# Eight and six matmuls in one step in place of four, four, three and three: the feed-forward steps of a planned TensorE queue

## The chip, the cores and the metric

One core of one Trainium2 chip runs the whole program. Its engines (PE is TensorE, DVE is VectorE, ACT is ScalarE, POOL is GpSimd, SP is SyncE) each follow a queue of their own and meet by semaphores. The metric is the time of one execution on the device in microseconds (us), median of the runs.

## The reference

The input x is 2048 tokens of 256 features. It is normalised (`xn`), and three things are added:

```python
xn = _layernorm(x)
x = x + attention(xn) + ffn(xn)
# attention: 16 query heads of 16 features, 4 key/value heads, rotary positions, causal softmax
attn = jnp.einsum('bikgd,bjkd->bkgij', qg, k) * scale
attn = jnp.where(causal, attn, finfo.min)
p = jax.nn.softmax(attn)
out = jnp.einsum('bkgij,bjkd->bikgd', p, v).reshape(b, t, H * D) @ Wo
# ffn: 8 experts of width 176 (top 2 of a softmax router), and a shared expert of width 704
h = silu(x @ w_gate[e]) * (x @ w_up[e])          # every expert, every token
moe_out = sum over e of combine[e] * (h @ w_down[e])
shared = (silu(x @ sw_gate) * (x @ sw_up)) @ sw_down
return moe_out + shared * sigmoid(x @ shared_gate_w)
```

Attention is computed in bf16, the feed-forward part (FFN) in float32.

## The kernel before

A prologue (some 80 us) normalises, makes queries, keys and values, routes the tokens, and splits the FFN weights into a high and a low part. Then a hardware loop runs one body twice (two *turns*, `TURNS = 2`), and an epilogue projects and adds.

**A turn's attention.** It takes two key/value groups, thus 8 blocks of 512 queries (`BLOCKS`), each with 4 query heads. For each block, *score* steps multiply queries by keys into one of two PSUM banks (`ps_m`, L1119, and for a diagonal tile a second matmul that adds the mask, L1122), and DVE takes the row maxima (*max*, L962). When a block has all maxima, they are turned (*turn_max*, *join*). Then *escore* steps (L1145) compute the transposed scores into one of two banks `ps_e`, ACT takes the exponential into `prob` (*exp*, L736), POOL cuts the diagonal (*causal*), and for every four of them a *values* step (L1162) multiplies by the values. The scores of block b+1 run in the same stretch as the escores of block b (`AHEAD = 1`). A turn has 320 score, 320 escore and 80 values steps.

**A turn's FFN.** The 17 slices (`FT`) of 128 hidden features and 4 chunks (`CPB`) of 256 tokens make 68 *tiles*. All weights are two float32 parts, so on PE a tile is

- *gate*: 4 matmuls (2 halves of the features, 2 parts of the weights) into half a bank of `ps_gu` (L1192), then *up*: 4 more into its other half;
- ACT *tanh* (L750), DVE *silu* (L1010), POOL *weigh* (L658), DVE *hidden* (L1018), ACT *high* (L758), POOL *low* (L664): one instruction of 256 columns each;
- *down*: 3 matmuls for the first 128 tokens into `ps_d` (L1209), then *rest*: 3 for the other 128.

`ps_gu` has two banks (`GU_BANKS`), a bank is freed by *hidden*; `h_hi` and `h_lo` are rings of three (`F_RING`), freed when *rest* is done. *tanh* waits for `gu_full`, which the last matmul of *up* signals; *high* waits for `dn_done`, which the last of *rest* signals. On PE, *gate* waits for `h_ok` and *down* for `lo_ok`; *up* and *rest* wait for nothing.

**The order.** `plan_body()` writes the order of all steps when the program is built. It plays the turn through with a length for each step (`length`), one clock for each engine, and a handover time, in units of its own: a score of 512 columns has length 512, a max of 512 columns 1440, an exp 1144, a values step 662, gate and up 1045 each, down and rest 785 each. At each point it takes the step with the smallest `order`: the time at which it could start, and for two kinds a correction:

```python
            order = start
            if kind in FFN_KINDS:
                order += FFN_BIAS * (pe_ffn / sums[1] - pe_attention / sums[0]) + FFN_LATE
            if kind == "score":
                ahead = pe_done["score"] / pe_all["score"] - pe_done["escore"] / pe_all["escore"]
                order += SCORE_BIAS * ahead - SCORE_FIRST
```

Here `FFN_BIAS = 900`, `FFN_LATE = 200`, `SCORE_BIAS = 1650`, `SCORE_FIRST = 360`; `pe_ffn / sums[1]` is the share of the FFN's PE length that is placed, `pe_attention / sums[0]` that of the attention. Each engine then carries out its own steps in that order and no other.

Of the kernel before, what the change touches and what calls it, by code (L numbers as in the profile page):

```python
# [7 lines left out]
P = 128  # L8
# [8 lines left out]
KT = HID // P  # L17
# [10 lines left out]
FT = ET + ST  # L28
SUB = 256
CHUNKS = T // SUB  # L30
CPB = CHUNKS // TURNS
# [3 lines left out]
M_BANKS, E_BANKS, GU_BANKS = 2, 2, 2  # L35
# [7 lines left out]
F_RING = 3  # L43
# [33 lines left out]
def plan_body():  # L77
# [28 lines left out]
    def length(step):  # L106
        kind = step[0]
        if kind in ("score", "max"):
            w = width(step[2], step[3])
            diag = P if step[3] == BLOCKS[step[1]][1] else 0  # L110
            return w + diag if kind == "score" else 160 + 2.5 * w
        if kind in ("escore", "exp"):
            w = BLK - first_query(step[1], step[2])
            return w if kind == "escore" else 120 + 2.0 * w
        if kind == "values":
            return 150 + BLK - first_query(step[1], step[2])
        return {"negate": 1100, "causal": 1500, "turn_max": 512, "join": 820, "out": 1150, "turn_out": 1040,
                "divide": 2400, "gate": 1045, "up": 1045, "tanh": 640, "silu": 810, "weigh": 1650, "hidden": 810,
                "high": 740, "low": 1650, "down": 785, "rest": 785, "chunk_out": 1150}[kind]


    maxima, probs = [], []
    for b, (_, qb) in enumerate(BLOCKS):
# [3 lines left out]
            probs += [("escore", b, j, h) for h in range(GROUP)]  # L127
    tiles = [(c, t) for c in range(CPB) for t in range(FT)]
    blocks = range(len(BLOCKS))
    FFN_KINDS = ("gate", "up", "down", "rest")  # L130
    streams = {
        "score": ("pe", maxima), "turn_max": ("pe", [("turn_max", b) for b in blocks]),
        "escore": ("pe", probs), "values": ("pe", [("values", b, j) for b in blocks for j in range(key_tiles(b))]),
        "causal": ("pool", [("causal", b, j) for b in blocks for j in range(key_tiles(b)) if on_diagonal(b, j)]),
        "turn_out": ("pe", [("turn_out", b) for b in blocks]),
        "exp": ("act", [("exp", *s[1:]) for s in probs]), "out": ("act", [("out", b) for b in blocks]),
        "gate": ("pe", [("gate", *s) for s in tiles]), "up": ("pe", [("up", *s) for s in tiles]),
        "rest": ("pe", [("rest", *s) for s in tiles]), "tanh": ("act", [("tanh", *s) for s in tiles]),
        "silu": ("dve", [("silu", *s) for s in tiles]), "weigh": ("pool", [("weigh", *s) for s in tiles]),
        "hidden": ("dve", [("hidden", *s) for s in tiles]), "high": ("act", [("high", *s) for s in tiles]),  # L140
        "low": ("pool", [("low", *s) for s in tiles]), "down": ("pe", [("down", *s) for s in tiles]),
# [12 lines left out]
    def needs(kind, n, step):  # L154

        def of(other, m):
            return [streams[other][1][m]] if m >= 0 else []
        if kind == "turn_max":
            return [("negate", step[1])] + of("out", step[1] - QTE_RING)
        if kind == "score":  # L160
            return of("turn_max", step[1] - AHEAD)
        if kind == "escore":
            return of("exp", n - E_BANKS) + ([("join", step[1])] if step[2] == 0 else [])
        if kind == "exp":
            return of("escore", n) + of("values", n // GROUP - P_RING // GROUP)
        if kind == "values":
            masked = [("causal", *step[1:])] if on_diagonal(*step[1:]) else []
            return of("exp", GROUP * n + GROUP - 1) + masked + (of("out", step[1] - 1) if step[2] == 0 else [])
        if kind == "out":
            return [("values", step[1], key_tiles(step[1]) - 1)] + ([("divide", step[1] - 1)] if step[1] else [])  # L170
        if kind == "causal":
            return [("exp", *step[1:], GROUP - 1)]
        if kind == "turn_out":
            return of("out", n)
        if kind == "chunk_out":
            return [("rest", step[1], FT - 1)]
        return {"gate": lambda: of("hidden", n - GU_BANKS), "up": lambda: of("gate", n),
                "rest": lambda: of("down", n), "tanh": lambda: of("up", n),
                "silu": lambda: of("tanh", n), "weigh": lambda: of("silu", n),
                "hidden": lambda: of("weigh", n) + of("low", n - 2),  # L180
                "high": lambda: of("hidden", n) + of("rest", n - F_RING), "low": lambda: of("high", n),
                "down": lambda: of("low", n) + (of("chunk_out", step[1] - 1) if step[2] == 0 else [])}[kind]()

    while True:
        best = None
        for kind, (engine, queue) in streams.items():
            n = at[kind]
            if n == len(queue):
                continue
            step = queue[n]  # L190
# [8 lines left out]
            start = max(clock[engine], ready)  # L199
# [9 lines left out]
        if emptied < len(slots):  # L209
            step = slots[emptied]  # L210
            source = {"max": "score", "join": "turn_max", "divide": "turn_out"}[step[0]]
            start = max(clock["dve"], done[(source, *step[1:])])
# [4 lines left out]
        _, start, kind, engine, step, from_slot = best  # L217
# [3 lines left out]
        if from_slot:  # L221
            emptied += 1
            slots_done.append(done[step])
            if kind == "max" and step[2:] == (TPB * (BLOCKS[step[1]][1] + 1) - 1, BLOCKS[step[1]][1], GROUP - 1):
                step = ("negate", step[1])
# [15 lines left out]
def build(nc, a, out):  # L241
# [7 lines left out]
    n_tiles = CPB * FT  # L249
# [14 lines left out]
    with ExitStack() as ctx:  # L264
# [775 lines left out]
        def _(pe):  # L1040
# [65 lines left out]
            with pe.Fori(0, TURNS) as turn:  # L1106
                n_m = n_x = n_v = 0
                for step in steps:
# [58 lines left out]
                    if step[0] == "turn_out":  # L1167
# [6 lines left out]
                                              ident_f[:, :])  # L1174
                        mm.then_inc(m_full, 1)
                        n_m += 1
                    if step[0] in ("gate", "up"):
                        _, c, t = step
                        tile = c * FT + t
                        g = 0 if step[0] == "gate" else 1  # L1180
                        if g == 0 and t == 0:

                            if c == 0:
                                pe.wait_ge(s_lo, n_pieces - len(BY_DVE))
                                pe.wait_ge(s_lo_v, len(BY_DVE))
                            pe.wait_ge(st_x[c % 2], turn * (16 * CPB // 2) + 16 * (c // 2 + 1))
                        if g == 0:

                            pe.wait_ge(h_ok, turn * n_tiles + tile + 1)
                        for k in range(KT):  # L1190
                            for half_w in range(2):
                                mm = pe.matmul(ps_gu[:, tile % GU_BANKS, g, :], w_gu[half_w][:, k, g, t, :],  # L1192
                                               x_c[:, c % 2, k, :], start=(k == 0 and half_w == 0),
                                               stop=(k == KT - 1 and half_w == 1))
                        if g == 1:
                            mm.then_inc(gu_full, 1)
                    if step[0] in ("down", "rest"):
                        _, c, t = step
                        tile = c * FT + t
                        m = 0 if step[0] == "down" else 1  # L1200
                        if m == 0:

                            pe.wait_ge(lo_ok, turn * n_tiles + tile + 2 + 1)
                            if t == 0:

                                pe.wait_ge(d_copied, turn * CPB + c + 1)
                        tokens = slice(m * P, (m + 1) * P)
                        for n, (hp, wp) in enumerate(((h_hi, 0), (h_hi, 1), (h_lo, 0))):
                            mm = pe.matmul(ps_d[:, m, :], hp[:, tile % F_RING, tokens], w_dn[wp][:, t, :],  # L1209
                                           start=(t == 0 and m == 0 and n == 0), stop=(t == FT - 1 and n == 2),  # L1210
                                           skip_group_check=True)
                        if m == 1:
                            mm.then_inc(dn_done, 1)


            def turn(n):
# [105 lines left out]
```

## Time and profile before

| what | value |
|---|---|
| time, median of 3 runs | 691.39 us (690.18 to 691.68) |
| span of the profiled execution, first to last instruction | 686.6 us |
| PE busy | 610.5 us, 89% of the span |
| DVE busy | 556.0 us, 81% |
| ACT busy | 456.1 us, 66% |
| POOL busy | 283.2 us, 41% |
| first turn, second turn | about 82 to 370 us, about 372 to 667 us |

The page gives no other time for the profiled execution than its span; the median lies 4.8 us above the span. A matmul's record lasts longer than the time by which it holds up the next one (its end is modelled), so PE's rate is to be read from the distance between starts.

### The profile page before, as it was taken

The numbers are of one execution on the slowest core, as the hardware profiler recorded it, in microseconds if no ns is written. First come the engines' busy times: TensorE is split into PE (matmuls) and PEld (weight loads), VectorE is DVE, ScalarE is ACT, GpSimd is POOL, SyncE is SP. The second block draws the span as 40 slices with busy tenths as digits, with TensorE's granted clock in tenths as the row PEclk, the third lists the DMA queues.
The fourth block names the chain that finished last, engine by engine and source line by source line (L and its number), as shares of the span: only waits on it lengthen the run. The fifth ranks groups of instructions, "written<-read, shape, count | busy, mean of one in ns | idle before, by whom it ended". The sixth has DMA issues, their size and how long they took to land.

```text
span 686.6 us, 16340 instructions
## 1 busy us (share of the span) xinstructions
PE 610.5 (89%) x4344; PEld 426.0 (62%) x4418; DVE 556.0 (81%) x1231; ACT 456.1 (66%) x1000; POOL 283.2 (41%) x367
## 2 busy tenths in 40 slices
PE   3451699999999999999997999999999999999983
PEld 1221478757755586666775688568555676666772
DVE  6999699989989999898522999999898989896224
ACT  3564153485488848888883543873888668888873
POOL 2586255424513253233362555235223442323562
PEclk9785799999999999999998999999999999999996
DMA  8636510100000000300002001000100001100027
GB/s 256 197 115 207 157 25 1 32 17 1 1 32 2 18 2 1 70 1 18 1 2 83 8 2 33 16 2 1 32 1 17 2 2 45 27 13 5 2 75 249
DMA packets 32944, 30.44 MB, mean 44 GB/s; under 512 B 13488, under 2 KB 26176, under 8 KB 32848
## 3 DMA queue, kind: packets, MB, share of 16 engines
q1 hardware_dynamic: 31712, 24.92, 12.1%
q0 software_dynamic: 1136, 4.39, 2.3%
q8 instruction: 42, 0.69, 0.4%
q14 instruction: 54, 0.44, 0.2%
HBM read 19.99 MB, written 8.66 MB: 42 GB/s over the span
## 4 chain that ended last, share of the span: by engine, by line
PE 75%; DVE 13%; issue 5%; DMA 3%; ACT 1%; SPq 0%; POOL 0%; DVEq 0%; POOLq 0%; ACTq 0%
PE ps_gu L1192 18%; PE ps_e L1145 17%; PE ps_m L1119 17%; PE ps_d L1209 13%; PE ps_o L1162 6%; DVE mx L962 3%; DVE prob L844 3%; PE ps_m L1122 2%; DMA scr_y<-room 1%; DMA scr_g<-c_t 1%; DMA room<-scr_y 1%; DVE stats L806 1%; PE ps_m L1173 1%; PE ps_m L1132 1%; DVE qte L851 1%
## 5 line engine op out<-in xcount | busy, mean ns | idle before, releaser
L962 DVE TENSOR_REDUCE mx<-ps_m 128x1 f32<-128x512 f32 (+3 forms) x640 | 370.1, 606 | 44.9 <-PE ps_m L1122 25.1
L736 ACT ACTIVATE prob<-ps_e 128x512 bf16<-128x512 f32 (+3 forms) x640 | 317.9, 533 | 57.1 <-PE ps_e L1145 46.3
L1119 PE MATMUL ps_m<-k_z,q_st 128*128 128x512 bf16 (+3 forms) x598 | 207.1, 354 | 7.7 <-issue 3.6
L1192 PE MATMUL ps_gu<-x_c,w_gu 128*128 128x256 f32 x1088 | 205.1, 314 | 3.5 <-DVE room L1018 2.5
L1145 PE MATMUL ps_e<-qte,k_z 128*128 128x512 bf16 (+3 forms) x610 | 198.7, 349 | 2.6 <-DVE mx L962 0.6
L658 POOL TENSOR_TENSOR room<-room,c_c 128x256 f32<-128x256 f32 x136 | 99.5, 732 | 245.7 <-DVE room L1010 231.3
L1192 PEld LDWEIGHTS ps_gu<-x_c,w_gu 128*128 128x128 f32 x1088 | 159.5, 193 | 17.9 <-DVE room L1018 3.3
L1209 PE MATMUL ps_d<-w_dn,h_hi 128*128 128x256 f32 x544 | 138.5, 338 | 0.0
L664 POOL TENSOR_TENSOR h_lo<-room,h_hi 128x256 fp32r<-128x256 f32 x136 | 99.3, 731 | 64.2 <-ACT h_hi L758 63.5
L750 ACT ACTIVATE room<-ps_gu 128x256 f32<-128x256 f32 x136 | 52.3, 384 | 71.8 <-PE ps_gu L1192 71.2
L1209 PEld LDWEIGHTS ps_d<-w_dn,h_hi 128*128 128x128 f32 x544 | 93.3, 192 | 9.6 <-issue 0.5
L1119 PEld LDWEIGHTS ps_m<-k_z,q_st 128*128 128x128 bf16 x640 | 61.5, 97 | 60.5 <-DVE mx L962 21.6
L1145 PEld LDWEIGHTS ps_e<-qte,k_z 128*128 128x128 bf16 x640 | 60.5, 97 | 51.1 <-ACT prob L736 26.2
L758 ACT CAST h_hi<-room 128x256 fp32r<-128x256 f32 x136 | 55.2, 406 | 55.1 <-DVE room L1018 28.0
L1018 DVE TENSOR_TENSOR room<-ps_gu,room 128x256 f32<-128x256 f32 x136 | 56.8, 418 | 24.9 <-POOL h_lo L664 17.2
L1209 PE MATMUL ps_d<-w_dn,h_lo 128*128 128x256 f32 x272 | 76.4, 281 | 0.0
L1010 DVE SCALAR_TENSOR_TENSOR room<-room,ps_gu 128x256 f32<-128x256 f32 x136 | 56.4, 415 | 22.0 <-ACT room L750 18.6
L648 POOL TENSOR_SCALAR_AFFINE_SELECT prob<-prob 128x512 bf16<-128x512 bf16 x64 | 40.7, 636 | 51.5 <-ACT prob L736 51.2
L1162 PE MATMUL ps_o<-prob,v_st 128*32 128x512 bf16 (+3 forms) x640 | 58.8, 358 | 1.9 <-issue 0.7
L1122 PE MATMUL ps_m<-mask_m,ident 128*128 128x128 bf16 x256 | 55.4, 224 | 0.4
L1209 PEld LDWEIGHTS ps_d<-w_dn,h_lo 128*128 128x128 f32 x272 | 51.2, 188 | 0.0
L1162 PEld LDWEIGHTS ps_o<-prob,v_st 128*32 128x32 bf16 x640 | 16.4, 93 | 39.5 <-issue 24.9
(119 smaller groups left out, 331.7 us busy)
## 6 DMA issues: line engine op xcount, KB each, us to landing
x_c<-scr_x SPq DMA_DIRECT2D x10, 256.0 KB, 2.7
room<-in_wdn POOLq DMA_DIRECT2D x4, 544.0 KB, 4.8
scr_y<-room SPq DMA_DIRECT2D x8, 256.0 KB, 2.0
room<-in_wgu SPq DMA_DIRECT2D x3, 544.0 KB, 5.9
k_z<-in_wgu SPq DMA_DIRECT2D x3, 544.0 KB, 8.3
q_st<-scr_q SPq DMA_DIRECT2D x20, 64.0 KB, 2.5
k_z<-scr_k SPq DMA_DIRECT2D x20, 64.0 KB, 2.6
c_c<-scr_e SPq DMA_DIRECT2D x10, 128.0 KB, 2.5
```

The source lines that it names most:

```text
L658: nc.gpsimd.tensor_tensor(act_c[:, n_w % 2, :], act_g[:, n_w % 2, :], c_c[:, c % 2, 0 if t < ET else 1, :], ALU.mult).then_inc(ac_ok, 1)
L664: nc.gpsimd.tensor_tensor(h_lo[:, n_l % F_RING, :], h_sb[:, n_l % 2, :], h_hi[:, n_l % F_RING, :].bitcast(F32), ALU.subtract).then_inc(lo_ ...
L736: nc.scalar.activation(prob[:, n_x % P_RING, off:], ps_e[:, n_x % E_BANKS, off:], ACT.Exp, scale=SCALE).then_inc(e_exp, 1)
L962: nc.vector.tensor_reduce(mx[:, i % TPB, h, kb:kb + 1], ps_m[:, n_m % M_BANKS, 0:width(i, kb)], AX.X, ALU.max).then_inc(m_free, 1)
L1010: nc.vector.scalar_tensor_tensor(out=act_g[:, n_g % 2, :], in0=tanh[:, n_g % 2, :], scalar=1.0, in1=ps_gu[:, n_g % GU_BANKS, 0, :], op0=AL ...
L1018: nc.vector.tensor_tensor(h_sb[:, n_h % 2, :], ps_gu[:, n_h % GU_BANKS, 1, :], act_c[:, n_h % 2, :], ALU.mult).then_inc(h_ok, 1)
L1119: mm = pe.matmul(bank, q_st[:, half, i * P:(i + 1) * P], k_z[:, half, h, kb * BLK:kb * BLK + w], start=True, stop=kb < qb)
L1122: mm = pe.matmul(bank[:, w - P:w], ident[:, :], mask_m[:, :], start=False, stop=True)
L1145: mm = pe.matmul(bank[:, off:], k_z[:, half, h, j * P:(j + 1) * P], qte[:, b % QTE_RING, off:], start=True, stop=True)
L1162: mm = pe.matmul(ps_o[ROW * h:ROW * (h + 1), off:], v_st[:, half, j, :], prob[:, (GROUP * n_v + h) % P_RING, off:], start=(j == 0), stop=( ...
L1192: mm = pe.matmul(ps_gu[:, tile % GU_BANKS, g, :], w_gu[half_w][:, k, g, t, :], x_c[:, c % 2, k, :], start=(k == 0 and half_w == 0), stop=( ...
L1209: mm = pe.matmul(ps_d[:, m, :], hp[:, tile % F_RING, tokens], w_dn[wp][:, t, :], start=(t == 0 and m == 0 and n == 0), stop=(t == FT - 1 a ...
```

## The change

The two kinds *gate* and *up* become one kind *gate_up* of 8 matmuls, and *down* and *rest* become one *down* of 6, for PE and for the planner. The planner's lengths are 1130 for *gate_up* (1045 twice before) and 900 for *down* (785 twice before). The matmuls, their operands, their order within a tile, the waits and the signals are the same; no attention step can be placed any more between the two halves. The instructions of the other engines are the same; the order that the planner writes for all of them can be another.

```diff
-                "divide": 2400, "gate": 1045, "up": 1045, "tanh": 640, "silu": 810, "weigh": 1650, "hidden": 810,
-                "high": 740, "low": 1650, "down": 785, "rest": 785, "chunk_out": 1150}[kind]
+                "divide": 2400, "gate_up": 1130, "tanh": 640, "silu": 810, "weigh": 1650, "hidden": 810,
+                "high": 740, "low": 1650, "down": 900, "chunk_out": 1150}[kind]
...
-    FFN_KINDS = ("gate", "up", "down", "rest")
+    FFN_KINDS = ("gate_up", "down")
...
-        return {"gate": lambda: of("hidden", n - GU_BANKS), "up": lambda: of("gate", n),
-                "rest": lambda: of("down", n), "tanh": lambda: of("up", n),
+        return {"gate_up": lambda: of("hidden", n - GU_BANKS), "tanh": lambda: of("gate_up", n),
...
-                "high": lambda: of("hidden", n) + of("rest", n - F_RING), "low": lambda: of("high", n),
+                "high": lambda: of("hidden", n) + of("down", n - F_RING), "low": lambda: of("high", n),
...
-                    if step[0] in ("gate", "up"):
+                    if step[0] == "gate_up":
...
-                        if g == 0:
-
-                            pe.wait_ge(h_ok, turn * n_tiles + tile + 1)
-                        for k in range(KT):
-                            for half_w in range(2):
-                                mm = pe.matmul(ps_gu[:, tile % GU_BANKS, g, :], ...)
-                        if g == 1:
-                            mm.then_inc(gu_full, 1)
+                        pe.wait_ge(h_ok, turn * n_tiles + tile + 1)
+                        for g in range(2):
+                            for k in range(KT):
+                                for half_w in range(2):
+                                    mm = pe.matmul(ps_gu[:, tile % GU_BANKS, g, :], ...)
+                        mm.then_inc(gu_full, 1)
...
-                        m = 0 if step[0] == "down" else 1
-                        if m == 0:
...
+                        pe.wait_ge(lo_ok, turn * n_tiles + tile + 2 + 1)
...
+                        for m in range(2):
+                            tokens = slice(m * P, (m + 1) * P)
+                            for n, (hp, wp) in enumerate(((h_hi, 0), (h_hi, 1), (h_lo, 0))):
+                                mm = pe.matmul(ps_d[:, m, :], ...)
+                        mm.then_inc(dn_done, 1)
```

## Rows read from the trace of the kernel before

**Rows 1.** Page, parts 1 and 2: busy us (share) and instructions; granted clock in tenths.

```profile
PE 610.5 (89%) x4344; PEld 426.0 (62%) x4418; DVE 556.0 (81%) x1231; ACT 456.1 (66%) x1000; POOL 283.2 (41%) x367
...
PEclk9785799999999999999998999999999999999996
```

**Rows 2.** Windows: length, busy us of each engine (instructions), clock, DMA share, GB/s.

```profile
85.00:130.00 45.00, 43.61 (x331) 36.72 (x336) 42.56 (x96) 18.98 (x49) 26.13 (x37) 1.00 0.10 24
130.00:206.00 76.00, 74.95 (x517) 49.76 (x526) 68.92 (x143) 54.51 (x117) 25.88 (x37) 1.00 0.04 12
206.00:300.00 94.00, 92.63 (x657) 60.75 (x670) 84.35 (x175) 74.05 (x161) 32.45 (x47) 1.00 0.07 17
...
600.00:664.00 64.00, 63.24 (x481) 45.77 (x487) 36.19 (x90) 55.66 (x130) 29.10 (x43) 1.00 0.04 12
...
85.00:664.00 579.00, 563.98 (x4065) 397.33 (x4135) 475.59 (x1034) 411.73 (x929) 233.09 (x332) 0.99 0.06 16
```

**Rows 3.** Timeline of PE: start us, us, instruction, out<-in, shapes, count.

```profile
302.18 0.38 PE L1119 MATMUL ps_m<-k_z,q_st 128*128 128x512 bf16 x1
302.21 0.82 PE L1192 MATMUL ps_gu<-x_c,w_gu 128*128 128x256 f32 x4
302.87 0.39 PE L1119 MATMUL ps_m<-k_z,q_st 128*128 128x512 bf16 x1
303.10 0.38 PE L1145 MATMUL ps_e<-qte,k_z 128*128 128x512 bf16 x1
...
305.16 0.38 PE L1119 MATMUL ps_m<-k_z,q_st 128*128 128x512 bf16 x1
305.47 0.40 PE L1162 MATMUL ps_o<-prob,v_st 128*32 128x512 bf16 x4
305.80 0.34 PE L1119 MATMUL ps_m<-k_z,q_st 128*128 128x384 bf16 x1
```

**Rows 4.** Timeline of PE where 17 FFN matmuls stand in a row.

```profile
86.44 0.28 PE L1209 MATMUL ps_d<-w_dn,h_lo 128*128 128x256 f32 x1
86.56 0.40 PE L1209 MATMUL ps_d<-w_dn,h_hi 128*128 128x256 f32 x2
...
87.28 1.11 PE L1192 MATMUL ps_gu<-x_c,w_gu 128*128 128x256 f32 x8
```

**Rows 5.** Timeline of the weight loads (PEld) of the same eight matmuls.

```profile
87.16 1.03 PEld L1192 LDWEIGHTS ps_gu<-x_c,w_gu 128*128 128x128 f32 x8
```

**Rows 6.** Groups, 85 to 664 us: busy us, mean ns, idle before (releasers).

```profile
L962 DVE TENSOR_REDUCE mx<-ps_m 128x1 f32<-128x512 f32 (+3 forms) x627 | 364.8, 610 | 41.9 <-PE ps_m L1122 22.0 <-PE ps_m L1119 12.6 <-DVE qte L983 0.5
...
L1192 PEld LDWEIGHTS ps_gu<-x_c,w_gu 128*128 128x128 f32 x1058 | 154.4, 191 | 13.9 <-issue 0.9 <-DVE room L1018 0.9
...
L1018 DVE TENSOR_TENSOR room<-ps_gu,room 128x256 f32<-128x256 f32 x134 | 56.0, 418 | 23.1 <-POOL h_lo L664 17.2 <-POOL room L658 5.1 <-DVE o_all L1000 0.4
```

**Rows 7.** Groups by form, whole span: the full maximum and the full exponential.

```profile
L962 DVE TENSOR_REDUCE mx<-ps_m 128x1 f32<-128x512 f32 x448 | 295.2, 686 | 19.6 <-PE ps_m L1119 12.6 <-PE ps_m L1122 2.4 <-DVE qte L983 0.5
L736 ACT ACTIVATE prob<-ps_e 128x512 bf16<-128x512 f32 x448 | 251.0, 597 | 41.2 <-PE ps_e L1145 32.1 <-PE ps_o L1162 0.7
```

**Rows 8.** Waits, 85 to 664 us: who waited for whom, us, times, longest.

```profile
ACT room L750 <- PE ps_gu L1192: 57.0, 62, 9.4
...
PEld ps_e L1145 <- ACT prob L736: 26.2, 106, 0.4
ACT h_hi L758 <- PE ps_d L1209: 26.2, 38, 1.5
...
PEld ps_m L1119 <- DVE mx L962: 20.7, 77, 0.8
```

**Rows 9.** Groups, 600 to 664 us, the last part of the second turn.

```profile
L736 ACT ACTIVATE prob<-ps_e 128x512 bf16<-128x512 f32 (+3 forms) x96 | 47.0, 518 | 7.2 <-PE ps_e L1145 5.7 <-PE ps_o L1162 0.4
...
L1192 PE MATMUL ps_gu<-x_c,w_gu 128*128 128x256 f32 x112 | 21.0, 314 | 0.0
L1209 PE MATMUL ps_d<-w_dn,h_hi 128*128 128x256 f32 x72 | 18.7, 342 | 0.0
...
L758 ACT CAST h_hi<-room 128x256 fp32r<-128x256 f32 x16 | 6.5, 406 | 0.1
...
L750 ACT ACTIVATE room<-ps_gu 128x256 f32<-128x256 f32 x14 | 5.4, 385 | 1.3 <-PE ps_gu L1192 1.2
```

More of the change, by code:

```diff
@@ L136, in plan_body @@
         "exp": ("act", [("exp", *s[1:]) for s in probs]), "out": ("act", [("out", b) for b in blocks]),
-        "gate": ("pe", [("gate", *s) for s in tiles]), "up": ("pe", [("up", *s) for s in tiles]),
-        "rest": ("pe", [("rest", *s) for s in tiles]), "tanh": ("act", [("tanh", *s) for s in tiles]),
+        "gate_up": ("pe", [("gate_up", *s) for s in tiles]), "tanh": ("act", [("tanh", *s) for s in tiles]),
         "silu": ("dve", [("silu", *s) for s in tiles]), "weigh": ("pool", [("weigh", *s) for s in tiles]),
@@ L175, in needs @@
         if kind == "chunk_out":
-            return [("rest", step[1], FT - 1)]
-        return {"gate": lambda: of("hidden", n - GU_BANKS), "up": lambda: of("gate", n),
-                "rest": lambda: of("down", n), "tanh": lambda: of("up", n),
+            return [("down", step[1], FT - 1)]
+        return {"gate_up": lambda: of("hidden", n - GU_BANKS), "tanh": lambda: of("gate_up", n),
                 "silu": lambda: of("tanh", n), "weigh": lambda: of("silu", n),
                 "hidden": lambda: of("weigh", n) + of("low", n - 2),
-                "high": lambda: of("hidden", n) + of("rest", n - F_RING), "low": lambda: of("high", n),
+                "high": lambda: of("hidden", n) + of("down", n - F_RING), "low": lambda: of("high", n),
                 "down": lambda: of("low", n) + (of("chunk_out", step[1] - 1) if step[2] == 0 else [])}[kind]()
@@ L1176, in _ @@
                         n_m += 1
-                    if step[0] in ("gate", "up"):
+                    if step[0] == "gate_up":
                         _, c, t = step
                         tile = c * FT + t
-                        g = 0 if step[0] == "gate" else 1
-                        if g == 0 and t == 0:
+                        if t == 0:
                             if c == 0:
@@ L1186, in _ @@
                             pe.wait_ge(st_x[c % 2], turn * (16 * CPB // 2) + 16 * (c // 2 + 1))
-                        if g == 0:
-                            pe.wait_ge(h_ok, turn * n_tiles + tile + 1)
-                        for k in range(KT):
-                            for half_w in range(2):
-                                mm = pe.matmul(ps_gu[:, tile % GU_BANKS, g, :], w_gu[half_w][:, k, g, t, :],
-                                               x_c[:, c % 2, k, :], start=(k == 0 and half_w == 0),
-                                               stop=(k == KT - 1 and half_w == 1))
@@ L1195, in _ @@
-                        if g == 1:
-                            mm.then_inc(gu_full, 1)
-                    if step[0] in ("down", "rest"):
+                        pe.wait_ge(h_ok, turn * n_tiles + tile + 1)
+                        for g in range(2):
+                            for k in range(KT):
+                                for half_w in range(2):
+                                    mm = pe.matmul(ps_gu[:, tile % GU_BANKS, g, :], w_gu[half_w][:, k, g, t, :],
+                                                   x_c[:, c % 2, k, :], start=(k == 0 and half_w == 0),
+                                                   stop=(k == KT - 1 and half_w == 1))
@@ L1198, in _ @@
+                        mm.then_inc(gu_full, 1)
+                    if step[0] == "down":
                         _, c, t = step
                         tile = c * FT + t
-                        m = 0 if step[0] == "down" else 1
-                        if m == 0:
[L1203 to L1213, printed above, removed]
+                        pe.wait_ge(lo_ok, turn * n_tiles + tile + 2 + 1)
@@ new lines, in _ @@
+                        if t == 0:
+                            pe.wait_ge(d_copied, turn * CPB + c + 1)
+                        for m in range(2):
+                            tokens = slice(m * P, (m + 1) * P)
+                            for n, (hp, wp) in enumerate(((h_hi, 0), (h_hi, 1), (h_lo, 0))):
+                                mm = pe.matmul(ps_d[:, m, :], hp[:, tile % F_RING, tokens], w_dn[wp][:, t, :],
+                                               start=(t == 0 and m == 0 and n == 0), stop=(t == FT - 1 and n == 2),
+                                               skip_group_check=True)
```

## The prediction

> **What bounds the kernel now.** I read the page first. PE is busy for 610.5 of 686.6 us, DVE for 556.0, ACT for 456.1, POOL for 283.2 [rows 1]. The granted clock is at its upper level (2.4 GHz) in nearly every slice of the two turns, so the clock plays no part. Then I cut the turns into stretches. Over 85 to 664 us PE is busy for 564.0 of 579.0 us, which leaves it 15.0 us of recorded idle time; in the early stretches DVE is nearly as full (42.6 of 45 us, then 68.9 of 76, then 84.4 of 94), and at the end of a turn, where scores are few, ACT is (55.7 of 64 us) [rows 2]. So PE sets the end, with DVE close behind in the first three quarters of a turn and ACT close behind in the last. A busy share overstates a pipelined PE, so I checked the distance between starts. A score and four FFN matmuls take 302.87 - 302.18 = 0.69 us, a score alone 303.10 - 302.87 = 0.23, so an FFN step of four is 0.46 to 0.48 us; a score and a values step take 0.64, so values cost about 0.42 [rows 3]. PE streams nearly all the time.
>
> The waits say the same from the other side. The weight loads of escores waited 26.2 us for exponentials and those of scores 20.7 us for maxima [rows 8], mostly while earlier matmuls still ran, since PE itself was idle for only 15.0. DVE waited for scores from PE 34.6 us (22.0 and 12.6) before its maxima [rows 6]. The FFN's other engines wait long (ACT 57.0 us for gate and up, 26.2 for down [rows 8]), but nothing at the end hangs on that.
>
> **The change, part by part.**
>
> *The matmuls.* None is added or removed: 68 tiles x 14 matmuls x 2 turns = 1904 of 256 columns, before and after. What could change is their rate when eight or six stand together. The trace has a run of seventeen: from 86.44 to 87.28 us seven starts pass, 0.120 us each, and the eight of gate and up take (1.11 - 0.28) / 7 = 0.119 us each [rows 4]. In groups of four between attention steps it was 0.46 to 0.48 / 4 = 0.115 to 0.120. So the new steps take 8 x 0.12 = 0.96 and 6 x 0.12 = 0.72 us, and the PE time of a tile stays 1.68 us. Term: 0. Bounds: the two readings differ by at most 0.005 us, which over 1904 matmuls is 9 us up; I take 0, since the long run is the form that the change makes and the lower reading is rounded.
>
> *The weight loads.* One of an FFN matmul lasts 191 ns [rows 6], longer than the 120 ns between starts, but the eight of that run take 1.03 us, so they start (1.03 - 0.19) / 7 = 0.12 us apart and overlap each other [rows 5]. The Trainium skill (TensorE: Matmul & The Clock Gate, section on weight-path perf modes) says that the fast weight load brings no win for float32 weights. By that, taken alone, one would expect runs of such matmuls to go at the pace of their loads; the row decides that they do not, and the case has its place among the rivals below. Term: 0.
>
> *Waits and signals.* Gate waited, up did not; down waited, rest did not. The merged steps keep the two waits. Tanh may start when the eighth matmul ends, as before, and high is released by the sixth. A tile now holds its bank for less time, as nothing stands between gate and up: that shortens ACT's 57.0 and 26.2 us of waiting, which lie beside PE's work and end nothing. Term: 0; if the cover were gone and the 15.0 us of PE idle time hung on it, 15.0 down.
>
> *Coarser steps.* DVE empties two score banks, 686 ns each for a full one [rows 7], so it has 1.37 us of work stored when both are full. Between two scores PE now puts 0.96 (or 0.72) in place of 0.48 (or 0.36). With one escore (0.23) that is 1.19 us and still covered; with a values step as well it is 1.61, and DVE stands still for 0.24. That hurts only where the scores are then late for the next block, since DVE has 8 to 10% to spare in the stretches [rows 2]. On the other side, an attention run between two FFN steps is twice as long, and in it PE can put only two scores ahead of DVE: scores at 0.23 each and escores at 0.23 plus a quarter of 0.42 are 0.57 us a pair against 0.686 for the maximum, so a run of four pairs costs up to 2 x 0.12 = 0.24 us of PE waiting after the first two. A turn has 80 such runs if each holds four pairs; 160 x 0.24 = 38 us is the upper bound if no FFN step is ever placed there, 0 the lower. The planner sees those waits and puts an FFN step into them where one is ready. I take +3 us, near the lower end.
>
> *The order.* This is the part that I hold to be decisive. Adding the planner's lengths over a turn, PE had 354,144 of attention and 68 x 3660 = 248,880 of FFN, 603,024 in all, against 544,080 on DVE: the planner saw PE as the bound, as the trace does. With 2030 for a tile the FFN is 138,040, PE 492,184, and DVE is the bound by 51,896, a tenth. But in time the tile has not become cheaper: a max of 1440 units takes 0.686 us (2.1 units a nanosecond), a gate of 1045 took 0.48 (2.2), a gate_up of 1130 will take 0.96 (1.2). The planner will see idle time on PE that does not exist, and put FFN steps into it. An FFN step goes ahead of a waiting score when 200 + 900 x lead is less than that wait, lead being the FFN's share done less the attention's. A pair of score and escore with its part of values is 512 + 512 + 166 = 1190 units of PE against 1440 of DVE, so waits of 250 and more come up all the time and allow a lead of 0.1 to 0.3. FFN work thus moves from the end of a turn to its start.
>
> What that costs is read from the end of a turn [rows 9]. In 600 to 664 us there are 112 gate and up matmuls and 72 + 36 of down, 220 x 0.12 = 26.4 us of PE's 63.2. Without them PE has 37 us of work there, and ACT has 55.7 - 16 x 0.406 - 14 x 0.385 = 43.8 us plus the 7.2 us that it waits anyway before exponentials, 51. The FFN is the cover that keeps PE busy while ACT sets the pace of attention. What is moved to the front costs PE its full 1.68 us a tile there, since PE has no room, and saves less at the end. If 0.1 of the FFN is moved (7 tiles of the 18 or so there), PE has 63.2 - 11.8 = 51.4 and ACT 51 + 9 x 0.79 + 2 x 0.4 = 59: compared with PE's 51.4 plus its own small waits (0.8) the stretch is some 4 to 7 us longer than the work that is left in it, 8 to 14 us for two turns. If 0.2 is moved, it is 54 against 40, up to 28 us. The lower bound is 0, if the planner's lead is what it was. I take +6, since ACT's 7.2 us of waits are in part PE's doing and shrink.
>
> *Sum.* 0 + 0 + 0 + 3 + 6 = +9 us on the profiled span of 686.6, or 695.6; the median lies 4.8 us above the span, so 691.4 + 9 = 700.
>
> **The rivals.**
>
> *PE no longer waits (faster).* The same mistake of the planner can help. It books a gate_up at 0.54 us on DVE's scale (1130 / 2.1 ns) and PE needs 0.96. So PE comes back to each score and escore later than planned, and finds the bank free each time. For it speaks that PE's waits for maxima and exponentials are many (77 and 106 [rows 8]); against it that only 15.0 us of PE idle time are there to be won [rows 2], some of it at the change of turns. If half goes and the order keeps enough FFN for the end: 691.4 - 7 = 684. It decides from the point at which the FFN's lead does not grow by more than about 0.05.
>
> *Nothing to measure.* PE streams the same columns, and both effects above are a few microseconds of opposite sign: 691.4.
>
> *The FFN runs out early.* If the lead grows to 0.25, the last quarter of attention has no FFN in either turn. PE has (564 - 228) / 4 = 84 us of work in it, with 1904 x 0.12 = 228 for the FFN; DVE has (475.6 - 2 x 56) / 4 = 91 and a quarter of its 41.9 us of waits, 101 in all [rows 2, 6]. That is 17 us if DVE sets the pace and the 28 worked out above if ACT does: 708 to 719, and 719 as its price, since the end of a turn is ACT's. Against it speaks that each tenth of lead costs an FFN step 90 more units in the planner's comparison.
>
> *The weight loads set the pace.* If steps of eight and six went at 191 ns a load with only the first hidden by a score (0.23), a tile would take 14 x 0.191 - 2 x 0.23 = 2.2 us against 14 x 0.191 - 4 x 0.23 = 1.75: 136 x 0.46 = 63 us, 754. Rows 4 and 5 speak against it. The Trainium skill's sentence on float32 weights (same page and section) is what would lead one to it.
>
> **How the numbers follow.** A measurement of this kernel tells about 0.2% (1.4 us) from no change. Slower by 2 to 20 us with an order that leans forward: 0.45, its own range 693.5 to 711. FFN run out early: 0.14. Weight loads: 0.02. Nothing to measure: 0.13. Faster: 0.26. So slower 0.61, same 0.13, faster 0.26. The range reaches from 682, which takes in the faster case with all but its best end, to 717, which leaves out most of the case in which the FFN runs out and that of the weight loads.
>
> **What would show it.** Right: FFN matmuls 0.12 us apart in groups of eight and six; more tiles than now (16 gate and up in 85 to 130 us) early in a turn; in the last 60 us of a turn fewer than 14, with PE's idle time and its waits for exponentials up; DVE with more waits before its maxima early on. Wrong: FFN groups slower than 0.13 us a matmul (weight loads); the tiles as evenly spread as now (then the order is harmless, and the time is 684 to 692); PE's idle time below 15 us over the turns. The prediction fails above all if the planner's bias holds the FFN back as it does now, for the order was reasoned from its rules and sums and not worked out step by step.

## The result and the profile after: 746.9 us, 8.1% slower

The changed kernel takes 746.86 us (median of 4 runs, 746.26 to 747.53), the kernel before 691.15 us beside it; the ratio is 1.081, 95% interval 1.079 to 1.083. That is 55.7 us more, six times the 9 us forecast and outside the range, which ended at 717.

The profiled execution spans 744.5 us, 57.9 more than before. The page, with the busy time of each engine:

```profile
PE 656.9 (88%) x4418; PEld 420.3 (56%) x4418; DVE 557.0 (75%) x1231; ACT 460.7 (62%) x1000; POOL 284.1 (38%) x367
...
PE 68%; DVE 14%; issue 8%; ACT 6%; DMA 2%; POOL 1%; ACTq 0%; POOLq 0%; DVEq 0%; SPq 0%
```

DVE, ACT and POOL did the same work in the same time as in [rows 1], within 1%; their shares fell only because the span grew. PE's busy time rose by 46 us, but this is the share that must not be believed: a matmul's record lasts longer than the time by which it holds up the next, and matmuls that stand apart overlap less. (74 matmul records of the trace before are missing as well, 4344 of 4418, so its sum was too low.) The second line is the chain that ended last, by engine. Before, it read:

```profile
PE 75%; DVE 13%; issue 5%; DMA 3%; ACT 1%; SPq 0%; POOL 0%; DVEq 0%; POOLq 0%; ACTq 0%
```

PE has a smaller share of it now, and ACT and "issue" have larger ones.

Were the matmuls of the long steps slower? The timeline of PE, in a dense stretch:

```profile
112.12 0.40 PE L1204 MATMUL ps_d<-w_dn,h_hi 128*128 128x256 f32 x2
112.36 0.28 PE L1204 MATMUL ps_d<-w_dn,h_lo 128*128 128x256 f32 x1
112.48 0.39 PE L1117 MATMUL ps_m<-k_z,q_st 128*128 128x512 bf16 x1
```

112.12 to 112.48 is three matmuls, 0.12 us each, as in [rows 3, 4]. So PE's own work is what it was, and the 55.7 us are time in which it waited, but for a few microseconds at a lower clock (last section).

Where? The stretches of the first turn, which now ends at about 400 us (before: 370), as in [rows 2], and the last 60 us of both turns:

```profile
85.00:130.00 45.00, 44.32 (x330) 37.13 (x330) 34.91 (x78) 19.24 (x51) 27.08 (x39) 0.96 0.11 25
130.00:206.00 76.00, 75.00 (x546) 57.18 (x544) 62.99 (x134) 42.99 (x100) 37.43 (x53) 1.00 0.05 15
206.00:300.00 94.00, 92.21 (x650) 60.48 (x649) 77.23 (x165) 63.10 (x140) 36.55 (x52) 1.00 0.03 10
...
340.00:400.00 60.00, 51.63 (x297) 18.88 (x295) 27.68 (x65) 48.53 (x108) 9.44 (x15) 0.94 0.01 2
660.00:720.00 60.00, 52.84 (x306) 19.72 (x305) 33.16 (x75) 50.35 (x107) 8.27 (x13) 0.97 0.08 28
```

In the early stretches POOL, which carries mostly FFN work, has 53 and 52 instructions where it had 37 and 47: the FFN has moved forward. In the last 60 us of a turn POOL's 15 and 13 instructions are mask cuts, not FFN. The line of the gate and up matmuls over the first turn shows it directly (duration min/median/max, first and last start):

```profile
L1189 PE MATMUL ps_gu<-x_c,w_gu x520: 277/282/562, 84.7 to 304.3; 128*128 128x256 f32 x174
```

Its last start is at 304 us in a turn that lasts to 400. Before, there were 112 of them from 600 to 664 us, just ahead of the end of the second turn at 667 [rows 9]; now there are none in the last 95 us. 156 of the turn's 320 escores start after it. What is left (but for 24 matmuls of down) is attention alone, and PE has to wait for DVE and ACT (groups, 340 to 400 us: busy, mean ns, idle before):

```profile
L1143 PE MATMUL ps_e<-qte,k_z 128*128 128x512 bf16 (+3 forms) x103 | 35.4, 357 | 5.6 <-ACT prob L734 3.7
...
L1143 PEld LDWEIGHTS ps_e<-qte,k_z 128*128 128x128 bf16 x102 | 9.9, 98 | 23.5 <-ACT prob L734 19.9 <-issue 1.5
```

The waits from 85 to 720 us:

```profile
PEld ps_e L1143 <- ACT prob L734: 64.7, 198, 1.0
...
PEld ps_m L1117 <- DVE mx L960: 49.6, 156, 0.6
...
DVE mx L960 <- PE ps_m L1120: 34.6, 63, 3.2
...
DVE mx L960 <- PE ps_m L1117: 29.3, 72, 1.5
```

The loads of escores waited 64.7 us for exponentials and those of scores 49.6 for maxima, against 26.2 and 20.7 in [rows 8]. DVE waited 63.9 us for scores, against 34.6 in [rows 6]. Where in a turn do the loads wait? The same two rows from 85 to 300 us, while the FFN lasts, and from 300 to 400:

```profile
PEld ps_m L1117 <- DVE mx L960: 12.4, 40, 0.6
...
PEld ps_e L1143 <- ACT prob L734: 10.2, 36, 0.6
...
PEld ps_e L1143 <- ACT prob L734: 23.0, 65, 1.0
...
PEld ps_m L1117 <- DVE mx L960: 11.8, 37, 0.6
```

The kernel before, from 85 to 300 us:

```profile
PEld ps_e L1145 <- ACT prob L736: 10.9, 44, 0.4
...
PEld ps_m L1119 <- DVE mx L962: 8.7, 34, 0.6
```

While there is FFN work, the loads wait 22.6 us, against 19.6 before. Nearly all of the rise is in the last 100 us, with 34.8 us; before, 3.0 us came after 300. An estimate of what this stretch costs: after the last gate_up, PE has at most 248 scores and escores x 0.22, 48 masks x 0.06, 40 values steps x 0.42 and 24 FFN matmuls x 0.12, together 77 us if all were of full width, and the turn takes 95. So PE waits for some 18 us there, and for about as much in the second turn (its last gate_up starts at 630 us, its last values step at 725): some 36 us, the larger part of the 55.7. The forecast had priced this loss at 6.

### The profile page after: what moved, and what is told of

Its sections match the earlier page's. It is cut to its first block, busy times and chain, and to the rows that moved or that the text cites. A ratio compares the mean times of both kernels' runs of the same rounds, so it can differ in the third digit from the quotient of the medians.

```text
span 744.5 us, 16414 instructions
## 1 busy us (share of the span) xinstructions
PE 656.9 (88%) x4418; PEld 420.3 (56%) x4418; DVE 557.0 (75%) x1231; ACT 460.7 (62%) x1000; POOL 284.1 (38%) x367
## 3 DMA queue, kind: packets, MB, share of 16 engines
q1 hardware_dynamic: 31712, 24.92, 11.1%
## 4 chain that ended last, share of the span: by engine, by line
PE 68%; DVE 14%; issue 8%; ACT 6%; DMA 2%; POOL 1%; ACTq 0%; POOLq 0%; DVEq 0%; SPq 0%
PE ps_gu L1189 17%; PE ps_m L1117 17%; PE ps_e L1143 13%; PE ps_d L1204 12%; PE ps_o L1160 5%; ACT prob L734 5%; DVE mx L960 4%; DVE prob L842 3%; PE ps_m L1120 2%; DVE cmat L970 1%; DMA scr_g<-c_t 1%; DVE stats L804 1%; DVE qte L849 1%; PE ps_m L1171 1%; DVE k_z L823 0%
## 5 line engine op out<-in xcount | busy, mean ns | idle before, releaser
L734 ACT ACTIVATE prob<-ps_e 128x512 bf16<-128x512 f32 (+3 forms) x640 | 313.4, 532 | 55.4 <-PE ps_e L1143 39.5
L1117 PE MATMUL ps_m<-k_z,q_st 128*128 128x512 bf16 (+3 forms) x640 | 223.2, 357 | 11.7 <-issue 3.0
L1143 PE MATMUL ps_e<-qte,k_z 128*128 128x512 bf16 (+3 forms) x640 | 217.1, 356 | 13.8 <-ACT prob L734 8.9
L1189 PE MATMUL ps_gu<-x_c,w_gu 128*128 128x256 f32 x1088 | 167.7, 301 | 3.5 <-DVE room L1016 2.6
L1189 PEld LDWEIGHTS ps_gu<-x_c,w_gu 128*128 128x128 f32 x1088 | 145.9, 196 | 11.3 <-DVE room L1016 4.0
L1204 PE MATMUL ps_d<-w_dn,h_hi 128*128 128x256 f32 x544 | 121.5, 316 | 0.1
L1117 PEld LDWEIGHTS ps_m<-k_z,q_st 128*128 128x128 bf16 x640 | 61.2, 97 | 92.2 <-DVE mx L960 50.7
L1143 PEld LDWEIGHTS ps_e<-qte,k_z 128*128 128x128 bf16 x640 | 61.4, 97 | 87.0 <-ACT prob L734 66.5
L1204 PEld LDWEIGHTS ps_d<-w_dn,h_hi 128*128 128x128 f32 x544 | 90.0, 191 | 6.9 <-ACT room L763 0.7
L1008 DVE SCALAR_TENSOR_TENSOR room<-room,ps_gu 128x256 f32<-128x256 f32 x136 | 56.5, 416 | 26.2 <-ACT room L748 25.6
L993 DVE RECIPROCAL o_rec<-ps_m 128x16 f32<-128x16 f32 x16 | 4.0, 252 | 60.7 <-PE ps_m L1171 60.7
```

Source lines behind the costliest of these rows:

```text
L734: nc.scalar.activation(prob[:, n_x % P_RING, off:], ps_e[:, n_x % E_BANKS, off:], ACT.Exp, scale=SCALE).then_inc(e_exp, 1)
L1008: nc.vector.scalar_tensor_tensor(out=act_g[:, n_g % 2, :], in0=tanh[:, n_g % 2, :], scalar=1.0, in1=ps_gu[:, n_g % GU_BANKS, 0, :], op0=AL ...
L1117: mm = pe.matmul(bank, q_st[:, half, i * P:(i + 1) * P], k_z[:, half, h, kb * BLK:kb * BLK + w], start=True, stop=kb < qb)
L1143: mm = pe.matmul(bank[:, off:], k_z[:, half, h, j * P:(j + 1) * P], qte[:, b % QTE_RING, off:], start=True, stop=True)
```

## The experiments

The theories at this point: (A) the order that leans forward is the loss; (B) the long steps are, whatever the order, because two banks cannot carry DVE and ACT over them; (C) long groups of FFN matmuls are slower on PE, already unlikely from the timeline above.

**Coarse steps in the old order.** Each gate is moved to just ahead of its up and each down to just ahead of its rest; nothing else is changed.

```diff
-    steps = plan_body()
+    steps = []
+    for step in plan_body():
+        if step[0] in ("up", "rest"):
+            steps.append(({"up": "gate", "rest": "down"}[step[0]], *step[1:]))
+        if step[0] not in ("gate", "down"):
+            steps.append(step)
```

> The order of the kernel before, with each gate moved to just ahead of its up and each down to just ahead of its rest, so that TensorE does eight and six matmuls in a row, and nothing else is changed: every other engine has its old order. If the order with its forward lean is the cause (theory A), this run keeps the FFN to the end of a turn and takes 691 to 700 us. If the coarse steps themselves are the cause, because PE then waits for the two score banks and the two escore banks (theory B), it takes 725 us or more. If FFN matmuls were slower in long groups (theory C), it is near 747 too, with more than 0.13 us between starts in a group; the trace after the change already speaks against that.

Measured: 740.24 us against 691.56 beside it, ratio 1.071 (1.067 to 1.074), +48.7 us. Here the FFN lasts to the end of the turn and no other engine's order has changed. Theory A alone falls, and B's "725 or more" is met with room. Here the loads wait in the middle of a turn: 37.8 us for maxima and exponentials from 85 to 300 us, against 19.6 before. The timeline of PE in this kernel shows how it happens:

```profile
329.75 0.39 PE L1150 MATMUL ps_e<-qte,k_z 128*128 128x512 bf16 x1
329.98 0.38 PE L1124 MATMUL ps_m<-k_z,q_st 128*128 128x512 bf16 x1
330.19 0.38 PE L1150 MATMUL ps_e<-qte,k_z 128*128 128x512 bf16 x1
330.41 0.38 PE L1124 MATMUL ps_m<-k_z,q_st 128*128 128x512 bf16 x1
330.96 0.39 PE L1150 MATMUL ps_e<-qte,k_z 128*128 128x512 bf16 x1 [0.17 <-ACT prob L741]
331.28 0.40 PE L1167 MATMUL ps_o<-prob,v_st 128*32 128x512 bf16 x4
331.61 0.39 PE L1124 MATMUL ps_m<-k_z,q_st 128*128 128x512 bf16 x1
331.83 0.59 PE L1150 MATMUL ps_e<-qte,k_z 128*128 128x512 bf16 x2
332.39 0.39 PE L1124 MATMUL ps_m<-k_z,q_st 128*128 128x512 bf16 x1
332.90 0.39 PE L1150 MATMUL ps_e<-qte,k_z 128*128 128x512 bf16 x1
333.13 0.38 PE L1124 MATMUL ps_m<-k_z,q_st 128*128 128x512 bf16 x1
333.16 1.30 PE L1197 MATMUL ps_gu<-x_c,w_gu 128*128 128x256 f32 x8
334.30 0.82 PE L1150 MATMUL ps_e<-qte,k_z 128*128 128x512 bf16 x2
```

For the first two pairs the starts are 0.22 us apart: the banks were free. From then on PE has to wait for them. Up to 333.13 there are six escores, four scores and a values step, 10 x 0.22 + 0.42 (a values step as in [rows 3]) = 2.6 us of work, and they take 3.38: 0.76 us of waiting in one attention run, 0.62 of it before the escores at 330.96 and 332.90, which waited for ACT. Six exponentials at 0.57 us each, as ACT runs there, are 3.4 us, so ACT sets the pace of this run. Then the eight FFN matmuls occupy PE until 334.30 (a score and eight matmuls in 1.17 us, so 0.12 us each, and theory C falls), and now the other side waits (the full timeline, same kernel):

```profile
334.49 0.38 ACT L755 ACTIVATE room<-ps_gu 128x256 f32<-128x256 f32 x1 [0.49 <-PE ps_gu L1197]
...
334.94 0.69 DVE L967 TENSOR_REDUCE mx<-ps_m 128x1 f32<-128x512 f32 x1 [0.70 <-PE ps_m L1124]
```

ACT, whose next step was the tanh of that very gate_up, stood still for 0.49 us, and DVE for 0.70 us for want of a score. What they missed there they have to make up in the next run, while PE waits. Over the whole span PE's loads waited for maxima three times and for exponentials twice as long as in [rows 8]:

```profile
PEld ps_m L1124 <- DVE mx L967: 63.4, 156, 2.0
PEld ps_e L1150 <- ACT prob L741: 53.6, 148, 0.8
```

**Cheap lengths for the four old steps.**

```diff
-                "divide": 2400, "gate": 1045, "up": 1045, ...
-                "high": 740, "low": 1650, "down": 785, "rest": 785, ...
+                "divide": 2400, "gate": 565, "up": 565, ...
+                "high": 740, "low": 1650, "down": 450, "rest": 450, ...
```

> The kernel before with its four steps, and only the planner's lengths cut to half of the new ones: gate and up 565 each, down and rest 450 each. Theory A: the FFN leans forward and runs out before the end of a turn, 725 to 747 us. Theory B: the steps stay fine, so 691 to 700 us. A value between says that price and coarseness both count.

Measured: 725.53 us, ratio 1.049 (1.044 to 1.053), +34.0 us. The order alone, with not one step made longer, costs this. So B alone falls too: there are two causes. The gate and up matmuls of the first turn:

```profile
L1192 PE MATMUL ps_gu<-x_c,w_gu x528: 276/282/562, 82.4 to 349.5; 128*128 128x256 f32 x176
```

The last values step of the turn starts at 386.5 us, so the FFN is out 37 us before the end; in the kernel before these two starts are 7 us apart. The loads waited 23.4 us for maxima and exponentials up to 350 us and 15.0 in the 38 us after.

**The old lengths for the merged steps.**

```diff
-                "divide": 2400, "gate_up": 1130, ...
-                "high": 740, "low": 1650, "down": 900, "chunk_out": 1150}[kind]
+                "divide": 2400, "gate_up": 2090, ...
+                "high": 740, "low": 1650, "down": 1570, "chunk_out": 1150}[kind]
```

> The changed kernel with the planner's lengths of a tile as before the change: gate_up 2090, down 1570. Theory A: the order leans no more than before, 691 to 702 us. Theory B: 725 us or more, with PE's waits for maxima and exponentials as high as after the change.

Measured: 725.74 us, ratio 1.050 (1.046 to 1.053), +34.2 us. This run splits the change into its two edits: merging the steps, with the order that the planner then writes, costs 34.2 us, and cutting their lengths the other 746.9 - 725.7 = 21.1. It is 14.5 us better than the old order with pairs. But the first part is no pure cost of length. The gate_up matmuls of the first turn:

```profile
L1189 PE MATMUL ps_gu<-x_c,w_gu x528: 274/282/562, 82.1 to 320.7; 128*128 128x256 f32 x176
```

The last values step starts at 388.6: the FFN is out 68 us early, though its length in the planner's sums is the old one and PE is the longest engine there again. The loads waited 21.5 us up to 321 us and 25.0 after. Over the whole span they waited 35.8 us for maxima and 58.8 for exponentials (after the change: 50.7 and 66.5), so the second half of what theory B expected holds for exponentials only roughly and for maxima not. Merging the steps moves the FFN forward by itself; which rule of the planner does that is open. The price is visible in the plan, though: `plan_body()` of this kernel ends its turn at 683,996 units, that of the kernel before at 638,358, which is 7.1% more against 5.0% measured. With the new short lengths it ends at 640,930, and the warning is gone.

**A stronger bias against a lead of the FFN, in the changed kernel.**

```diff
-FFN_BIAS, FFN_LATE, SCORE_BIAS, SCORE_FIRST = 900.0, 200.0, 1650.0, 360.0
+FFN_BIAS, FFN_LATE, SCORE_BIAS, SCORE_FIRST = 3600.0, 200.0, 1650.0, 360.0
```

> The changed kernel with FFN_BIAS 3600 in place of 900, which punishes a lead of the FFN four times as hard and leaves its lengths alone. Theory A: the FFN lasts until near the end of each turn and most of the loss is gone, 695 to 710 us. Theory B: the end of a turn gets better, but waits come in the middle, and the time stays at 725 us or more.

Measured: 738.85 us, ratio 1.069 (1.065 to 1.073), only 8.0 us below the changed kernel. Its loads of scores waited for maxima for longer than in any other kernel here:

```profile
PEld ps_m L1117 <- DVE mx L960: 70.8, 200, 1.1
```

As theory B had it, waits have moved from the end of a turn into it: the last gate_up starts at 367 us, 29 us before the last values step, and the loads waited 47.3 us up to there and 11.1 after. Holding the FFN back by force is not the same as a right length.

**One pair at a time in the old order.** The edit is that of the first experiment for gate and up alone, then for down and rest alone.

> The order of the kernel before with only gate moved to just ahead of its up (runs of eight), down and rest left apart. Theory B (a long FFN step between attention steps lets DVE and ACT run dry, and the longer attention run between two of them makes PE wait for banks): the longer step costs more, so 25 to 35 us of the 49 us of the run with both pairs, 715 to 727. A rival, that down is what counts because it holds the rings for the FFN's other engines: 691 to 700 here.

> The order of the kernel before with only down moved to just ahead of its rest (runs of six), gate and up left apart. Theory B: 10 to 20 us, 701 to 712. The rival, that the rings count: 725 or more. The two costs should add up to about 49 us.

Measured: 723.97 us, ratio 1.051 (1.049 to 1.052), +34.5 us for gate and up; 709.03 us, ratio 1.028 (1.026 to 1.030), +19.6 us for down and rest (before: 689.44). The sum is 54.1, a little over the 48.7 of both. The step that grows by 0.48 us costs 34.5 and the one that grows by 0.36 costs 19.6: not in proportion, in these two the longer one costs more for each us of length (72 against 54). The rival, that the rings held by down are what counts, falls.

**Half the columns for DVE and ACT.** Every maximum and every exponential is taken over half of its columns only; the other halves are left out. A full maximum falls from 686 to 422 ns and a full exponential from 597 to 383, not to half. Both kernels also clear the probabilities once in the prologue.

```diff
-                        nc.vector.tensor_reduce(..., ps_m[:, n_m % M_BANKS, 0:width(i, kb)],
+                        nc.vector.tensor_reduce(..., ps_m[:, n_m % M_BANKS, 0:width(i, kb) // 2],
...
-                        nc.scalar.activation(prob[:, n_x % P_RING, off:], ps_e[:, n_x % E_BANKS, off:],
+                        mid = (off + BLK) // 2
+                        nc.scalar.activation(prob[:, n_x % P_RING, off:mid], ps_e[:, n_x % E_BANKS, off:mid],
```

> The kernel before, with each maximum and each exponential taken over half of its columns, which leaves out half of both (the other half of the probabilities is what was there). DVE and ACT are then far from full, and PE has the same work. PE is the bound, so its time falls only by the waits that PE has: 672 to 688 us.

> The same halving of maxima and exponentials (half of both left out) in the order with both pairs. Theory B in the form that it is DVE's and ACT's work, nearly as much as PE's, that the two banks each can't store up: the cost of the pairs falls from 49 to 5 to 20 us over the halved kernel before. Theory B in the form that it is the latency of a round trip from PE to DVE or ACT and back, whatever the work is: 30 us or more remain. If it were neither (PE itself slower in long runs), all of the 49 us would remain.

Measured: 682.63 us for the halved kernel before (ratio 0.990, 0.988 to 0.991), 6.8 us less than the whole one; 706.96 us with both pairs (ratio 1.025, 1.023 to 1.027), 24.3 us above its halved partner. So this takes away half of the cost of the pairs, 48.7 to 24.3, which lies between what the two forms of theory B expected: half of it goes when a maximum and an exponential take some 0.4 less time, the rest remains even though DVE then has over a third of its time free. The waits of the halved kernel with pairs are still long:

```profile
PEld ps_m L1127 <- DVE mx L970: 46.4, 147, 2.9
PEld ps_e L1153 <- ACT prob L744: 36.0, 124, 0.7
```

That the rest is the round trip from PE to DVE or ACT and back fits these waits, and so does the load that is left; no run tells the two apart, and it stays open. The kernel before gained only 6.8 us when its neighbours were relieved, so it had few waits to lose.

**Other constants, for either kind of step.**

```diff
 # merged
-"gate_up": 1130 ... "down": 900 ... = 900.0, 200.0, 1650.0, 360.0
+"gate_up": 1800 ... "down": 1430 ... = 485.0, 478.0, 1888.0, 433.0
 # four steps
-"gate": 1045, "up": 1045 ... "down": 785, "rest": 785 ... = 900.0, 200.0, 1650.0, 360.0
+"gate": 978, "up": 978 ... "down": 781, "rest": 781 ... = 360.0, 204.0, 1151.0, 360.0
```

> The merged steps of eight and six with lengths near those of before (1800, 1430) and other constants of the order (FFN_BIAS 485, FFN_LATE 478, SCORE_BIAS 1888, SCORE_FIRST 433), so that an FFN step is put later against attention and the bias on a lead is weaker. If the coarse step has a cost of its own that no order of this planner takes away (theory B), it stays above the kernel before by 8 us or more; with a better fitting order the 34 us of the run with the old lengths should shrink: 700 to 715. If all of the loss were a matter of order (theory A), 688 to 696.

> The kernel before with its four steps and other constants (gate and up 978, down and rest 781, FFN_BIAS 360, FFN_LATE 204, SCORE_BIAS 1151). Both theories: PE idles for little in the kernel before, so there is little to win: 685 to 691 us. The run is for whether any version near here beats both kernels.

Measured: 710.32 us for the merged steps (before: 691.24; ratio 1.028, 1.025 to 1.031), +19.1 us, the best of the merged kernels; 691.48 us for the four steps (10 runs, ratio 1.002, 1.000 to 1.004), no gain. No version was found that beats the kernel before. In the merged one the FFN lasts to the end again (its last gate_up starts 5 us before the last values step), and PE is full there (340 to 372 us of a first turn that ends at about 382):

```profile
340.00:372.00 32.00, 31.61 (x242) 24.50 (x241) 9.71 (x28) 28.55 (x68) 18.00 (x26) 1.00 0.03 10
```

The waits have gone back into the turn, as in the first experiment: 40.5 us of the loads from 85 to 380, where the kernel before has 22.6.

Where the time went, then, as a sum: 19.1 us for the long steps in the best order found for them, 725.7 - 710.3 = 15.4 for the old lengths and constants of the order, which do not fit long steps (the run changed both, and does not tell them apart), and 21.1 for the new lengths. Together 55.6. The first is an upper bound, since a better order may exist; the split between the first two depends on how good that order is, and on the kernel before, which took 689.4 to 691.6 us beside these runs.

The waits put it in one picture: with long steps the loads wait either in the middle of a turn (old order, stronger bias, other constants) or, where the planner uses the FFN early, at its bare end (the changed kernel, and the old lengths).

## Why the prediction was wrong

The direction was right, and both mechanisms are there; the two sizes that carried the sum were far too small, and the two terms are not separate, as the sum took them to be.

*The first failed step is "The order", term "+6 us" of 0 to 28, in it the lead of 0.1.* In the trace the last gate_up starts 95 us before the end of a turn, with 156 of 320 escores still to come, and the stretches after it cost some 36 us in the two turns, by the estimate above. Cutting the lengths measured 21.1 with merged steps and 34.0 with four, the latter beyond the upper bound. The reasoning had one link wrong besides. It made the lead hang on the sum of lengths: PE from bound to spare, hence FFN forward. With the old sum and merged steps the FFN still ran out 68 us early. And the way from waits to lead does not come out: by the comparison as the prediction wrote it, a wait of 250 units allows a lead of (250 - 200) / 900 = 0.06, not 0.1 to 0.3, and the score's own correction, which starts at -360, was left out. The lead was a guess. It is nearer the rival "the FFN runs out early" (lead 0.25), which had a chance of 0.14 and 708 to 719 us, and it went beyond that too.

*The second is "Coarser steps", term "+3 us, near the lower end" of 0 to 38.* It measured 48.7 in the old order, beyond the upper bound, 34.2 with the old lengths, and 19.1 in the best order found. Three things were wrong in its working. First, it set 1.19 us of PE against "1.37 us of work stored when both are full"; DVE waited 0.70 us after one single gate_up step, so the banks were not both full there. DVE has less to spare than "8 to 10%" early in a turn: 42.56 of 45 us busy leaves 5% [rows 2]. Second, it priced PE's waiting in an attention run by the rate of the maxima alone, 0.24 us in four pairs; the run above lost 0.76 over six escores and four scores, 0.62 of it at escores that waited for ACT, so 38 was no upper bound. Third, it let the planner repair the damage ("puts an FFN step into them where one is ready") at no price. The planner did repair it: up to 300 us the loads of the changed kernel wait hardly more than before. But what it puts into these waits is taken from the end of the turn, which is the term above.

The two rivals that would have made the largest cost, an early end of the FFN and the upper bound of the coarse steps, were never added: 28 and 38 on 691 make 757, and the result lies under that. The range was made from one mechanism at a time.

*The rest.* The matmuls: right, 0.12 us apart in steps of eight and six. So the rival of the weight loads (754 us, close to the result by accident) is refuted by the pace; here the Trainium skill (TensorE: Matmul & The Clock Gate, section on weight-path perf modes) says that the fast weight load brings no win for float32. The prediction's reading of it, that groups might go at the pace of their loads of 0.19 us, is not borne out: the starts are 0.12 us apart. ACT's shorter waits for up "end nothing": right in kind, but they did not even get shorter (ACT waited 91.2 us for gate and up, 57.0 in [rows 8]). "PE no longer waits": wrong, PE's loads waited 114.3 us for banks in place of 46.9. The signs named for the right case came: more FFN early (17 gate_up from 85 to 130 us against 16, and 25 against 17.6 from 130 to 206), none late, more waits before the maxima.

## What to carry to other kernels

When two engines work through a pair of buffers and the second one is near 90% busy, the length of the step that the first one puts in between matters, and not only its total: in the old order here each microsecond by which such a step grew cost 54 to 72 us over 136 repetitions, though the work was the same. Compare filler steps with the slack of the buffers as measured, not as computed for full ones. (No run tried steps of fewer than four and three matmuls, so whether still shorter ones would pay is not shown.) And a planner's length is a ratio to its other lengths: if the cost of one kind is cut to half on paper, it is used up early, and what was to cover the last stage is gone. Longer steps at their old length did the same here, to a lesser degree, so look at where the filler ends in the trace before you trust the sum of lengths.

## What the runs showed that was not expected

The granted clock fell at the bare end of a turn. From 383.4 to 397 us in the changed kernel PE waited for ACT again and again (windows, the clock is the third number from the end):

```profile
383.40:386.80 3.40, 2.44 (x11) 0.77 (x11) 0.00 (x0) 3.23 (x8) 0.70 (x2) 1.00 0.00 0
386.80:390.20 3.40, 2.84 (x17) 0.99 (x16) 0.00 (x0) 2.12 (x9) 1.84 (x3) 0.79 0.01 2
390.20:393.60 3.40, 3.40 (x13) 1.31 (x12) 0.43 (x3) 2.79 (x6) 0.64 (x1) 0.50 0.00 0
393.60:397.00 3.40, 2.57 (x15) 0.79 (x14) 0.45 (x4) 2.53 (x7) 0.64 (x1) 0.70 0.00 0
```

It was at the lower level (1.2 GHz) for all of 390.2 to 393.6 us, after stretches in which PE ran 11 and 17 matmuls. Before, the clock was at the upper level from 340 us to the end of the turn (1.00 in each window up to 370 us) and lower only after it. The shares of these rows make about 7 us at the lower level up to 397 us, in which at most half as much work was lost, so it is a small part of the loss; it comes on top of the waits that stand before it.
